# One fused convolution and expert block on one core: the second half's routing, its order and its split over three engines rewritten

## The chip, the core and the metric

The kernel runs on one core of a Trainium2 chip. The core has TensorE (matrix products into PSUM, weights loaded beside them), VectorE, ScalarE (activations), GpSimd (called POOL in the profile) and SyncE, which issues the DMAs. The engines run their own instruction lists in order and wait for each other on semaphores. The metric is the device time of one execution in microseconds; lower is better.

## The reference

The input x is (16, 32, 16, 16) in float32: 16 images, 32 channels, 256 pixels each. The block has two residual parts.

```python
x = x + conv(ln_c(x), ...)       # ln_c: normalised over the 32 channels of a pixel
t = to_tokens(x)                 # (16, 256, 32)
t = t + ffn(ln_t(t), ...)        # ln_t: normalised over the 32 numbers of a token
```

The convolution part forms, for each image, a 32 x 224 correlation of the image with its seven row-shifted copies, multiplies it by a 7-tap column convolution, and subtracts a dilated 3-tap row convolution of a rolled, scaled image. The expert part has 8 experts, of which each token takes two: router logits are `t @ router_w + router_b`, softmax, top two, their two probabilities scaled to sum to one; the output is the weighted sum of the two experts' `t @ expert_w + expert_b`. A tie in the top two goes to the lower expert.

## The kernel before, in words

**Tiling.** Partitions hold 4 images by 32 channels ("quads"); 16 images make 4 packs, packs 0 and 1 the first half, packs 2 and 3 the second. A pack has 256 tokens per image, in two tiles of 128; a half has 4 tiles, the kernel 8. An expert **unit** is one image: 16 units, four a pack, numbered by pack. A unit's products are 256 tokens by 8 experts by 32, one PSUM bank (128 x 512).

**First stage** (to about 23 us, and again for the second half to about 31 us): the convolution. TensorE multiplies the mixed weights (`mixed_weights`, L914), VectorE turns them (`m_turned`, L581), and TensorE applies the column taps (`column_taps`, L937). The sum with the row taps is `t1` of a pack: VectorE adds it for the first pack of a half (`first_pack`, L626), ScalarE copies it for the second (`second_pack`, L446).

**Routing of a half.** `small_products` (L960) gives a pack's centred tokens and raw logits in one bank. ScalarE squares (`square2`, L451), VectorE sums (`square_sums2`, L648), ScalarE makes the logarithm, the variance, the exponential and its square (`rstd_start2`, `rstd_square2`, L457 to L467), VectorE corrects by one Newton step (L656, L662). Then VectorE runs a list of small steps on 128 x 64 numbers (8 experts for 8 token groups): scaled logits, plus bias, maximum, difference, tie key, key maximum, first choice, mask, second maximum (`dtop`), equality, key, maximum, second choice. ScalarE makes `e` = exp(dtop) (`second_weight`, L472); VectorE makes `den` = 1 + e, its reciprocal `w1st`, the mixture `mix`, `w1r` = w1st times the reciprocal root, and `gater` = mix x w1r (L773). Each step is done for two streams, one a pack; the two alternate so that one fills the other's latency.

**Experts.** `expert_products(p)` (L1031) makes four units. Of each unit the products are multiplied by the gates, by one of two ways. VectorE does it straight from PSUM (`gate_products`, L779), or ScalarE copies the bank (`product_copy`, L477) and GpSimd multiplies the copy (L365). In the kernel before GpSimd has units 0 to 6, VectorE 7 to 15. A bank is free for a later unit when VectorE's product or ScalarE's copy is done. `expert_sum(h, t)` (L1051) adds the 8 gated expert parts of one tile by transposing matmuls into an output bank. For tiles 4 and 5 GpSimd first adds the parts in pairs (`pairs`, L372), so that four matmuls do instead of eight.

**Bias of the experts.** GpSimd makes `gate` = mix x w1st for the half (`gates`, L379), TensorE turns it by products with the identity, one per tile (`gates_turned`, L971), ScalarE copies the result (`gates_out`, L483), TensorE multiplies it with the biases (`bias`, L1000). `residual_out` (L1009) adds `t1`.

**Order.** All of it is written by hand at the end of each engine's block; an engine that waits holds up all that stands behind it. For the change these lists matter: VectorE (L840 to L853), GpSimd (L383 to L392), ScalarE (L491 to L513), TensorE (L1070 to L1102). VectorE copies the three finished output groups (`finish`, L785), SyncE sends each.

Of the kernel before, what the change touches and what calls it, by code (L numbers as in the profile page):

```python
# [5 lines left out]
def metaformer_block_kernel(nc, x, p2, p3, p4, w6, w7, router_w, router_b, expert_w, expert_b, out):  # L6
# [47 lines left out]
    POOL_UNITS = [0, 1, 2, 3, 4, 5, 6]  # L54
    VECTOR_UNITS = [v for v in range(N) if v not in POOL_UNITS]
    PAIR_TILES = [4, 5]

    SUM_ORDER = [0, 1, 2, 3, 4, 5, 6, 7]
    G_SCALE = float(S) ** -0.5 * float(CK) ** -0.5
# [9 lines left out]
    with ctx:  # L69
# [3 lines left out]
        def sem(name):  # L73
# [11 lines left out]
        eb_sb = sb("eb_sb", [QE, C])  # L85
        quad_of = sb("quad_of", [QE, QUADS])
        eb_bd = sb("eb_bd", [QE, 2 * QUADS, C])

# [14 lines left out]
        eps_t = sb("eps_t", [128, 1])  # L103

# [31 lines left out]
        lgr = sb("lgr", [128, HALVES, GQ, E])  # L136
        lg = sb("lg", [128, HALVES, GQ, E])
        top1 = sb("top1", [128, HALVES, GQ])
        lgd = sb("lgd", [128, HALVES, GQ, E])
# [3 lines left out]
        lgd2 = sb("lgd2", [128, HALVES, GQ, E])  # L143
        eq2 = sb("eq2", [128, HALVES, GQ, E])
        key2 = sb("key2", [128, HALVES, GQ, E])
        kmax2 = sb("kmax2", [128, HALVES, GQ])
        hot2 = sb("hot2", [128, HALVES, GQ, E])
# [5 lines left out]
        mix2 = sb("mix2", [128, HALVES, GQ, E])  # L153
# [3 lines left out]
        gt_tok = sb("gt_tok", [QE, HALVES, HC])  # L157
        p_copy = sb("p_copy", [128, len(POOL_UNITS), SH, E, C])
        gated = sb("gated", [128, HALVES * TH, E, QUADS, C])
        paired = sb("paired", [128, len(PAIR_TILES), E // 2, QUADS, C])  # L160
# [15 lines left out]
        ps_y = [bank[0], bank[1], bank[3]]  # L176
# [33 lines left out]
        s_ident2, s_quad, s_w6n, s_xt6 = (sem(n) for n in ("s_ident2", "s_quad", "s_w6n", "s_xt6"))  # L210
# [14 lines left out]
        s_sr, s_s2, s_sum, s_outsb = (sem(n) for n in ("s_sr", "s_s2", "s_sum", "s_outsb"))  # L225
# [22 lines left out]
        def last_stream(h):  # L248
            return [f for f, (half, _) in enumerate(STREAMS) if half == h][-1]

# [32 lines left out]
        def _(sp):  # L283
# [15 lines left out]
            sp.dma_start(eb_sb[:, :], expert_b.unsqueeze(0).broadcast_to([QUADS, E, C])).then_inc(d_eb, 16)  # L299
            for g, (p, n) in enumerate(Y_GROUPS):  # L300
                sp.wait_ge(s_outsb, g + 1)
                sp.dma_start(out_v[:, p:p + n, :], out_sb[:, p:p + n, :]).then_inc(d_out, 16)
# [3 lines left out]
        def _(pool):  # L306
# [5 lines left out]
            pool.memset(eps_t[:, :], EPS_T).then_inc(s_eps, 1)  # L312

# [29 lines left out]
            def bias_weights():  # L343
                pool.wait_ge(d_eb, 16)
                pool.wait_ge(s_quad, 1)
                for r in range(2):
                    pool.tensor_tensor(eb_bd[:, r * QUADS:(r + 1) * QUADS, :],
                                       eb_sb[:, :].rearrange("p (o c) -> p o c", o=1).broadcast_to([QE, QUADS, C]),
                                       quad_of[:, :].rearrange("p (n o) -> p n o", o=1).broadcast_to([QE, QUADS, C]),
                                       ALU.mult).then_inc(s_ebbd, 1)  # L350
# [16 lines left out]
            def pairs(tile):  # L367

                k = PAIR_TILES.index(tile)
                for n in range(QUADS):  # L370
                    wait_gated(pool, tile // SH * QUADS + n)
                pool.tensor_tensor(paired[:, k, :, :, :], gated[:, tile, 0:E // 2, :, :],  # L372
                                   gated[:, tile, E // 2:E, :, :], ALU.add).then_inc(s_s2, 1)

            def gates(h):

                pool.wait_ge(s_mix, last_stream(h) + 1)
                pool.wait_ge(s_w1st, last_stream(h) + 1)
# [16 lines left out]
        def _(act):  # L395
# [8 lines left out]
            def rstd_start1(g):  # L404

                b0, b1 = blocks_of(g)
                act.wait_ge(s_eps, 2)
# [46 lines left out]
            def rstd_start2(f):  # L454
                h, g = stream_groups(f)
                act.wait_ge(s_ss2, sum(len(banks) for _, banks in STREAMS[:f + 1]))
                act.activation(ln2[:, h, g], ss2[:, h, g], ACT.Ln, bias=eps_t[:, :], scale=1.0 / C).then_inc(s_ln2, 1)  # L457

                act.activation(var2[:, h, g], ss2[:, h, g], ACT.Identity, bias=eps_t[:, :],
                               scale=1.0 / C).then_inc(s_var2, 1)  # L460
                act.wait_ge(s_ln2, f + 1)
                act.activation(y2[:, h, g], ln2[:, h, g], ACT.Exp, scale=-0.5).then_inc(s_y2, 1)

            def rstd_square2(f):
                h, g = stream_groups(f)
                act.wait_ge(s_y2, f + 1)
                act.activation(n2a[:, h, g], y2[:, h, g], ACT.Square).then_inc(s_n2a, 1)  # L467

            def second_weight(f):
                h, g = stream_groups(f)  # L470
                act.wait_ge(s_dtop, f + 1)
                act.activation(e2[:, h, g], dtop[:, h, g], ACT.Exp).then_inc(s_e2, 1)  # L472
# [34 lines left out]
            for unit in (0, 1, 2, 3, 4, 5):  # L507
                product_copy(unit)
# [620 lines left out]
```

## Time and profile before

| | us |
|---|---|
| median of two runs | 64.01 (63.79 and 64.23) |
| the profiled execution | 64.76 |
| its span, first to last instruction | 62.6 |

| engine | busy us | share of the span |
|---|---|---|
| TensorE, products | 50.4 | 80% |
| VectorE | 42.6 | 68% |
| ScalarE | 17.6 | 28% |
| GpSimd | 19.8 | 32% |

All times in the rows are from the start of the span. The time of an execution is longer than its span by what lies around it, here 2.2 us. "Line engine operation out<-in" names an instruction by the tiles that it writes and reads. "x2" means two instructions merged into a row, and the duration is from the first one's start to the last one's end. "[0.47 <-ACT n2a L467]" says that the engine sat idle for 0.47 us before the row and what ended that. The granted clock is a share of 2.4 GHz.

### The profile page before, as it was taken

What the parts mean: (1) busy time and instruction counts of PE and PEld (TensorE: products, weight loads), DVE (VectorE), ACT (ScalarE), POOL (GpSimd) and SP (SyncE); (2) the same over time, 40 slices, a digit from 0 to 9 for tenths busy, and PEclk for the clock granted to TensorE, in tenths of its full rate; (3) what the DMA queues carried; (4) which work ended last, traced back from release to release, by engine and by line L of the source; (5) the groups of instructions that cost most, each with busy time, mean ns of one, the idle gap of its engine ahead of it and who ended that gap; (6) DMA issues with size and microseconds to landing.
All of it is one profiled execution on the core that took longest, in us unless ns stands there. A gap on an engine that the chain in (4) does not pass through costs nothing.

```text
span 62.6 us, 1790 instructions
## 1 busy us (share of the span) xinstructions
PE 50.4 (80%) x694; PEld 38.4 (61%) x694; DVE 42.6 (68%) x141; ACT 17.6 (28%) x57; POOL 19.8 (32%) x47
## 2 busy tenths in 40 slices
PE   0999769969998999559999399099959799778930
PEld 0975358848885879348585184099625496356910
DVE  0026899899988930469998499999209994990220
ACT  5207263823022011670263985100043000021000
POOL 5820124509980000000000099991005301940000
PEclk9999999999999999999999965555569999999999
DMA  0763222200000000000000000000000000003122
GB/s 0 189 175 60 39 52 52 75 14 0 10 0 0 10 0 0 0 0 16 0 0 0 5 0 0 0 10 0 0 0 0 0 0 0 5 0 133 34 84 84
DMA packets 3386, 1.64 MB, mean 26 GB/s; under 512 B 2002, under 2 KB 3378, under 8 KB 3378
## 3 DMA queue, kind: packets, MB, share of 16 engines
q1 hardware_dynamic: 3378, 1.54, 9.5%
q8 instruction: 5, 0.08, 0.5%
q14 instruction: 3, 0.02, 0.1%
HBM read 1.01 MB, written 0.52 MB: 24 GB/s over the span
## 4 chain that ended last, share of the span: by engine, by line
PE 56%; DVE 18%; ACT 11%; POOL 6%; issue 5%; POOLq 0%; DVEq 0%
PE bank L880 12%; PE bank L1051 11%; PE bank L1031 6%; PE bank L914 5%; PE bank L937 5%; PE bank L971 5%; PE bank L1000 4%; DVE gated L779 3%; PE bank L1059 3%; ACT p_copy L477 3%; POOL paired L372 2%; ACT gt_tok L483 2%; PE bank L960 2%; PE bank L860 2%; POOL gated L365 2%
## 5 line engine op out<-in xcount | busy, mean ns | idle before, releaser
L365 POOL TENSOR_TENSOR gated<-p_copy,gater 128x512 f32<-128x512 f32 x7 | 7.2, 1045 | 22.6 <-ACT p_copy L477 22.6
L1051 PE MATMUL bank<-ident,gated 128*128 128x128 f32 x48 | 7.5, 323 | 2.1 <-POOL gated L365 1.6
L1051 PEld LDWEIGHTS bank<-ident,gated 128*128 128x128 f32 x48 | 6.8, 170 | 3.2 <-POOL gated L365 2.3
L880 PE MATMUL bank<-z_tok,xn_tok 32*32 32x192 f32 (+3 forms) x256 | 7.7, 309 | 0.7 <-POOL z_tok L332 0.7
L1031 PE MATMUL bank<-we,t 32*128 32x256 f32 x64 | 7.1, 456 | 1.0 <-ACT p_copy L477 1.0
L880 PEld LDWEIGHTS bank<-z_tok,xn_tok 32*32 32x32 f32 x256 | 6.6, 104 | 2.0 <-DVE xn_tok L568 1.1
L937 PE MATMUL bank<-xn,m_t 32*32 32x240 f32 (+3 forms) x224 | 5.9, 353 | 1.7 <-DVE m_t L581 1.7
L1031 PEld LDWEIGHTS bank<-we,t 32*128 32x128 f32 x64 | 4.5, 208 | 2.8 <-issue 2.6
L937 PEld LDWEIGHTS bank<-xn,m_t 32*32 32x32 f32 x224 | 4.4, 103 | 2.9 <-DVE m_t L581 2.2
L779 DVE TENSOR_TENSOR gated<-bank,gater 128x512 f32<-128x512 f32 x9 | 5.6, 678 | 0.9 <-PE bank L1031 0.9
L483 ACT ACTIVATE gt_tok<-bank 32x512 f32<-32x512 f32 x2 | 1.2, 586 | 15.3 <-PE bank L971 15.3
L477 ACT ACTIVATE p_copy<-bank 128x512 f32<-128x512 f32 x7 | 3.7, 590 | 0.9 <-PE bank L1031 0.9
L785 DVE COPY out_sb<-bank 128x256 f32<-128x256 f32 (+1 forms) x3 | 1.5, 510 | 3.3 <-PE bank L1051 3.3
L372 POOL TENSOR_TENSOR paired<-gated 128x512 f32<-128x512 f32 x2 | 2.5, 1267 | 3.7 <-DVE gated L779 3.7
L338 POOL TENSOR_TENSOR q_sb<-xn,p_sb 128x240 f32<-128x240 f32 x4 | 2.8, 702 | 2.4 <-DVE xn L575 2.4
L1059 PE MATMUL bank<-ident 128*128 128x128 f32 x10 | 2.3, 378 | 1.5 <-POOL ident L309 1.5
L914 PE MATMUL bank<-w_sb,gt_sb 128*128 128x224 f32 (+1 forms) x16 | 3.5, 359 | 0.0
L603 DVE SCALAR_TENSOR_TENSOR xt<-q_sb,w_neg,xt 128x416 f32<-128x416 f32 x4 | 3.4, 838 | 0.1
L648 DVE TENSOR_REDUCE ss<-sq 128x8 f32<-128x256 f32 x4 | 1.6, 416 | 2.7 <-ACT sq L451 2.6
L1059 PEld LDWEIGHTS bank<-ident 128*128 128x128 f32 x10 | 2.0, 273 | 2.3 <-POOL ident L309 1.5
L1000 PE MATMUL bank<-gt_tok,eb_bd 32*128 32x256 f32 x8 | 2.3, 400 | 1.4 <-ACT gt_tok L483 1.4
L529 DVE STREAM_TRANSPOSE xc_tok<-bank 128x256 f32<-128x256 f32 (+1 forms) x3 | 1.6, 520 | 2.6 <-PE bank L860 2.6
(89 smaller groups left out, 86.5 us busy)
## 6 DMA issues: line engine op xcount, KB each, us to landing
x_sb<-in_x_dram SPq DMA_DIRECT2D x2, 128.0 KB, 2.1
x_sb<-in_x_dram SPq DMA_DIRECT2D x1, 256.0 KB, 2.9
out_dram<-out_sb SPq DMA_DIRECT2D x1, 256.0 KB, 2.2
out_dram<-out_sb SPq DMA_DIRECT2D x2, 128.0 KB, 1.7
wr_sb<-in_L_ffn_expert_w_dram SPq DMA_DIRECT2D x4, 32.0 KB
p_sb<-in_L_conv_p_dram SPq DMA_DIRECT2D x1, 128.0 KB
w_sb<-in_L_conv_w_dram SPq DMA_DIRECT2D x1, 112.0 KB
w_sb<-in_L_conv_w_dram SPq DMA_DIRECT2D x1, 84.0 KB
```

The source lines that it names most:

```text
L365: pool.tensor_tensor(unit_slot(unit), p_copy[:, k, :, :, :], unit_gates(unit), ALU.mult).then_inc(s_srp, 1)
L372: pool.tensor_tensor(paired[:, k, :, :, :], gated[:, tile, 0:E // 2, :, :], gated[:, tile, E // 2:E, :, :], ALU.add).then_inc(s_s2, 1)
L477: act.activation(p_copy[:, k, :, :, :], product_bank(unit)[:, :].rearrange("p (t e c) -> p t e c", e=E, c=C), ACT.Copy).then_inc(s_pcopy, 1)
L603: ins = dve.scalar_tensor_tensor(acc, q_sb[:, p0:p1, o0 + off:o1 + off, :].rearrange("p i y w -> p i (y w)"), w6_neg[:, j:j + 1], x_sb[:, ...
L779: dve.tensor_tensor(unit_slot(unit), product_bank(unit)[:, :].rearrange("p (t e c) -> p t e c", e=E, c=C), unit_gates(unit), ALU.mult).the ...
L880: ins = pe.matmul(ps_g[p][slot * C:(slot + 1) * C, k0 * C:k1 * C], xn_tok[rows, p * BLOCKS + b, :], z_tok[rows, b0:b0 + k1 - k0, :].rearra ...
L914: ins = pe.matmul(ps_m[:, i * TAPS * C:(i + 1) * TAPS * C], gt_sb[0:KC[a], h, a, i, :, :].rearrange("m n c -> m (n c)"), w7_sb[0:KC[a], a, :],
L937: ins = pe.matmul(ps_conv[p][slot * C:(slot + 1) * C, 0:S] .rearrange("p (y w) -> p y w", w=W)[:, :, w0:w1], m_t[rows, h, p % PH, d, :], x ...
L1000: pe.matmul(ps_y[g][:, col:col + S], eb_bd[:, turn(p):turn(p) + QUADS, :].rearrange("p n c -> p (n c)"), gt_tok[:, h, token:token + S], st ...
L1031: ins = pe.matmul(product_bank(unit)[:, half * EC:(half + 1) * EC], t1[rows, p, half * TOK:(half + 1) * TOK], we[rows, :], start=True, sto ...
L1051: ins = pe.matmul(ps_y[g][:, col:col + TOK], part.rearrange("p n c -> p (n c)"), ident[:, :], start=first, stop=(tile == last_summed(g) an ...
L1059: pe.matmul(a_bank[:, 0:128], ident[:, :], ident[:, :], start=True, stop=True)
```

## The change

The functions before the second stage are untouched. What is changed:

- **VectorE's order.** `m_turned(1)` comes ahead of the two square sums of the first half. `first_pack(1)` comes after six routing steps, not eight. Units 0 and 1 are multiplied by VectorE, between the square sums and the Newton step of the second half; units 9 to 15 follow the routing.
- **Once a half in place of once a stream:** ScalarE's four instructions, the Newton step (`newton2`), `e`, `w1st` and `w1r`. `den` is made by ScalarE right behind `e`. Several routing tiles are written in place.
- **GpSimd** multiplies units 2 to 8: `gates(0)` first, then unit 2, then, once all scaled logits are read, units 3 to 6, `gates(1)`, units 7 and 8. The paired sums go; all eight tiles are summed from eight parts.
- **The gates are turned in one pass:** one 128 x 128 transposing matmul a half. The bias weights become a 128 x 4 x 128 table (`eb_unit`) with a block per tile, and the bias four products of 128 columns a half.
- **ScalarE:** copies 2 to 5, `gates_out(0)`, copies 6 to 8, `second_weight(1)`, `gates_out(1)`, and the copy of the first output group.
- **TensorE's order** from `expert_products(1)` on, and the banks: units 0 to 3 of every pack use banks 2 to 5; the third output group moves to bank 6.

The core of the diff (renamed tiles of the in-place steps and declarations left out):

```diff
-    POOL_UNITS = [0, 1, 2, 3, 4, 5, 6]
+    POOL_UNITS = [2, 3, 4, 5, 6, 7, 8]
...
-        ps_p = [[bank[2], bank[3], bank[4], bank[5]], [bank[6], bank[2], bank[3], bank[4]],
-                [bank[5], bank[6], bank[2], bank[3]], [bank[4], bank[5], bank[6], bank[2]]]
+        ps_p = [[bank[2 + n] for n in range(QUADS)] for _ in range(PACKS)]
...
-                for r in range(2):
-                    pool.tensor_tensor(eb_bd[:, r * QUADS:(r + 1) * QUADS, :],
...
+                pool.tensor_tensor(eb_unit[:, :, :, :].rearrange("p t n c -> p (t n) c"),
...
-            for unit in (0, 1):
-                gate_products(unit)
             gates(0)
-            gate_products(2)
-            gate_products(3)
-            for unit in (4, 5, 6):
+            gate_products(POOL_UNITS[0])
+
+            pool.wait_ge(s_rdsmall, PACKS)
+            for unit in POOL_UNITS[1:5]:
                 gate_products(unit)
             gates(1)
-            pairs(4)
-            pairs(5)
+            for unit in POOL_UNITS[5:]:
+                gate_products(unit)
...
+            def second_weight(h):
+                act.wait_ge(s_dtop, PH * (h + 1))
+                act.activation(e2[:, h, :], dtop[:, h, :], ACT.Exp).then_inc(s_e2, 1)
+                act.wait_ge(s_e2, h + 1)
+                act.activation(den[:, h, :], e2[:, h, :], ACT.Identity, bias=one[:, :]).then_inc(s_den, 1)
...
-            for unit in (0, 1, 2, 3, 4, 5):
+            for unit in POOL_UNITS[:4]:
                 product_copy(unit)
             gates_out(0)
-            second_weight(2)
-            second_weight(3)
-            product_copy(6)
+            for unit in POOL_UNITS[4:]:
+                product_copy(unit)
+            second_weight(1)
             gates_out(1)
+            finish(0)
...
+            def newton2(h):
+                dve.wait_ge(s_n2a, h + 1)
+                dve.wait_ge(s_var2, h + 1)
+                dve.scalar_tensor_tensor(n2b[:, h, :], n2a[:, h, :], -0.5, var2[:, h, :],
+                                         ALU.mult, ALU.mult).then_inc(s_rstd2, 1)
+                dve.wait_ge(s_rstd2, 2 * h + 1)
+                dve.scalar_tensor_tensor(rstd2[:, h, :], n2b[:, h, :], 1.5, y2[:, h, :],
+                                         ALU.add, ALU.mult).then_inc(s_rstd2, 1)
...
             first_pack(0)
+            m_turned(1)
             square_sums2(0)
             square_sums2(1)
-            m_turned(1)
-            gate_steps_of((0, 1), 0, 10)
+            newton2(0)
+            in_step(0, scaled_logits, logits, largest, below_largest, first_keys, first_key)
             first_pack(1)
-            gate_steps_of((0, 1), 10, 21)
+            in_step(0, first_choice, without_first, second_largest, second_equals, second_keys, second_key,
+                    second_choice, mixed_second)
+            first_weights(0)
+            in_step(0, mixed)
+            scaled_weights(0)
+            in_step(0, scaled_gates)
             square_sums2(2)
             square_sums2(3)
-            gate_steps_of((2, 3), 0, 21)
-            for unit in VECTOR_UNITS:
+            gate_products(0)
+            gate_products(1)
+            newton2(1)
+            in_step(1, scaled_logits, logits, largest, below_largest, first_keys, first_key, first_choice,
+                    without_first, second_largest, second_equals, second_keys, second_key, second_choice,
+                    mixed_second)
+            first_weights(1)
+            in_step(1, mixed)
+            scaled_weights(1)
+            in_step(1, scaled_gates)
+            for unit in VECTOR_UNITS[2:]:
                 gate_products(unit)
...
-                for t in range(TH):
-                    ins = pe.matmul(ps_gate[h][0:QE, t * TOK:(t + 1) * TOK],
-                                    gate[:, h, t, :, :].rearrange("p n e -> p (n e)"), ident[:, :],
-                                    start=True, stop=True)
-                ins.then_inc(s_gtg, 1)
+                pe.transpose(ps_gate[h][:, 0:TOK], gate[:, h, :, :, :].rearrange("p t n e -> p (t n e)"),
+                             ident[:, :]).then_inc(s_gtg, 1)
...
             expert_products(1)
-            expert_sum(0, 0)
-            expert_sum(0, 1)
             gates_turned(0)
             bias(0)
             residual_out(2)
             expert_products(2)
+            expert_sum(0, 0)
+            expert_sum(0, 1)
+            expert_products(3)
+            gates_turned(1)
+            residual_out(3)
+            bias(1)
             expert_sum(0, 2)
             expert_sum(0, 3)
-            expert_products(3)
-            residual_out(3)
             expert_sum(1, 0)
-            gates_turned(1)
-            bias(1)
             expert_sum(1, 1)
             expert_sum(1, 2)
             expert_sum(1, 3)
```

## Rows read from the trace of the kernel before

**Rows 1.** Busy time per engine in one-microsecond windows, with TensorE's granted clock (PEclk).
```profile
36.00:37.00 1.00, 0.92 (x3) 0.76 (x4) 1.00 (x3) 1.00 (x3) 0.92 (x1) 0.71 0.00 0
...
46.00:47.00 1.00, 0.32 (x2) 0.15 (x2) 0.07 (x1) 0.79 (x4) 0.00 (x0) 0.67 0.00 0
```

**Rows 2.** Timeline of TensorE: start, duration, line, out<-in, count [idle before <-releaser].
```profile
23.13 1.68 PE L914 MATMUL bank<-w_sb,gt_sb 128*128 128x224 f32 x8
...
27.38 2.94 PE L937 MATMUL bank<-xn,m_t 32*32 32x256 f32 x112 [1.48 <-DVE m_t L581]
...
36.08 3.01 PE L1031 MATMUL bank<-we,t 32*128 32x256 f32 x14 [1.04 <-ACT p_copy L477]
...
40.68 3.65 PE L1051 MATMUL bank<-ident,gated 128*128 128x128 f32 x16 [1.58 <-POOL gated L365]
...
48.53 1.15 PE L1031 MATMUL bank<-we,t 32*128 32x256 f32 x16
...
50.19 1.94 PE L1051 MATMUL bank<-ident,gated 128*128 128x128 f32 x16 [0.51 <-DVE gated L779]
...
54.86 1.06 PE L971 MATMUL bank<-ident,gate 128*32 128x128 f32 x8
```

**Rows 3.** Timeline of VectorE, second half; a duration is that of the whole group.
```profile
26.68 0.64 DVE L581 STREAM_TRANSPOSE m_t<-bank 128x448 f32<-128x448 f32 x1
...
28.13 0.35 DVE L670 TENSOR_TENSOR lgr<-bank,rstd 128x64 f32<-128x64 f32 x2
...
30.43 0.42 DVE L626 TENSOR_TENSOR t<-bank,xt 128x256 f32<-128x256 f32 x1
...
33.45 0.74 DVE L648 TENSOR_REDUCE ss<-sq 128x8 f32<-128x256 f32 x2
...
36.03 1.20 DVE L678 TENSOR_TENSOR lg<-lgr,rb_sb 128x64 f32<-128x64 f32 x2
...
38.53 2.09 DVE L697 SCALAR_TENSOR_TENSOR key<-lgd,rev 128x64 f32<-128x64 f32 x2
...
40.54 0.33 DVE L703 TENSOR_REDUCE kmax<-key 128x8 f32<-128x64 f32 x2
...
40.80 1.83 DVE L708 TENSOR_TENSOR hot<-key,kmax 128x64 f32<-128x64 f32 x2
...
46.92 0.27 DVE L741 TENSOR_SCALAR den<-e 128x8 f32<-128x8 f32 x2 [2.70 <-ACT e L472]
...
47.55 1.18 DVE L761 TENSOR_TENSOR mix<-mix,hot 128x64 f32<-128x64 f32 x2
...
48.92 0.52 DVE L773 TENSOR_TENSOR gater<-mix,w1r 128x64 f32<-128x64 f32 x2
...
49.36 3.07 DVE L779 TENSOR_TENSOR gated<-bank,gater 128x512 f32<-128x512 f32 x5
...
60.10 0.42 DVE L785 COPY out_sb<-bank 128x256 f32<-128x256 f32 x1 [1.32 <-PE bank L1051]
```

**Rows 4.** Timeline of ScalarE, second half.
```profile
33.90 0.30 ACT L457 ACTIVATE ln<-ss,eps_t 128x8 f32<-128x8 f32 x1 [1.20 <-DVE ss L648]
...
34.52 0.21 ACT L467 ACTIVATE n2a<-y 128x8 f32<-128x8 f32 x1
...
35.36 2.04 ACT L477 ACTIVATE p_copy<-bank 128x512 f32<-128x512 f32 x4
...
46.21 0.59 ACT L483 ACTIVATE gt_tok<-bank 32x512 f32<-32x512 f32 x1 [6.81 <-PE bank L971]
```

**Rows 5.** Timeline of GpSimd: two early products, then the long run.
```profile
11.93 0.25 POOL L340 TENSOR_TENSOR q_sb<-xn,p_sb 128x16 f32<-128x16 f32 x1
...
15.62 0.70 POOL L340 TENSOR_TENSOR q_sb<-xn,p_sb 128x16 f32<-128x16 f32 x1
...
36.08 2.08 POOL L365 TENSOR_TENSOR gated<-p_copy,gater 128x512 f32<-128x512 f32 x2 [17.49 <-ACT p_copy L477]
...
38.49 4.05 POOL L365 TENSOR_TENSOR gated<-p_copy,gater 128x512 f32<-128x512 f32 x4
```

More of the change, by code:

```diff
@@ L312, in _ @@
             pool.memset(eps_t[:, :], EPS_T).then_inc(s_eps, 1)
+            pool.memset(one[:, :], 1.0).then_inc(s_eps, 1)
             pool.memset(centre_wr[:, 0:QUADS * C], 0.0).then_inc(zeroed_centre, 1)
@@ L828, in _, with in_step @@
             rows(1)
-            GATE_STEPS = [newton2a, newton2b, scaled_logits, logits, largest, below_largest,
-                          first_keys, first_key, first_choice, without_first, second_largest, second_equals, second_keys,
-                          second_key, second_choice, denominators, mixed_second, first_weights, mixed, scaled_weights,
-                          scaled_gates]
-            def gate_steps_of(streams, r0, r1):
-                for r in range(r0, r1):
-                    for f in streams:
-                        GATE_STEPS[r](f)
+            def in_step(h, *steps):
+                for step in steps:
+                    for f in (2 * h, 2 * h + 1):
+                        step(f)
             first_pack(0)
+            m_turned(1)
             square_sums2(0)
             square_sums2(1)
-            m_turned(1)
-            gate_steps_of((0, 1), 0, 10)
+            newton2(0)
+            in_step(0, scaled_logits, logits, largest, below_largest, first_keys, first_key)
             first_pack(1)
-            gate_steps_of((0, 1), 10, 21)
+            in_step(0, first_choice, without_first, second_largest, second_equals, second_keys, second_key,
[4 more added lines that the diff above has]
+            in_step(0, scaled_gates)
             square_sums2(2)
             square_sums2(3)
-            gate_steps_of((2, 3), 0, 21)
-            for unit in VECTOR_UNITS:
+            gate_products(0)
[9 more added lines that the diff above has]
+            for unit in VECTOR_UNITS[2:]:
                 gate_products(unit)
-            for g in range(len(Y_GROUPS)):
-                finish(g)
+            for g in Y_ORDER:
+                if g > 0:
+                    finish(g)
         @block.tensor
@@ L994, in bias @@
                 pe.wait_ge(s_gtok, h + 1)
-                pe.wait_ge(s_ebbd, 2)
-                for p in range(h * PH, (h + 1) * PH):
-                    g = y_group_of(p * SH)
-                    col, token = (p - Y_GROUPS[g][0]) * S, (p - h * PH) * S
-                    first = opens(g, range(p * SH, (p + 1) * SH))
-                    pe.matmul(ps_y[g][:, col:col + S],
-                              eb_bd[:, turn(p):turn(p) + QUADS, :].rearrange("p n c -> p (n c)"),
-                              gt_tok[:, h, token:token + S], start=first, stop=False)
+                pe.wait_ge(s_ebbd, 1)
+                for t in range(TH):
+                    tile = h * TH + t
+                    g = y_group_of(tile)
+                    col = (tile - Y_GROUPS[g][0] * SH) * TOK
+                    first = opens(g, [tile])
+                    pe.matmul(ps_y[g][:, col:col + TOK], eb_unit[:, t, :, :].rearrange("p n c -> p (n c)"),
+                              gt_tok[:, h, :], start=first, stop=False)
             def residual_out(p):
```

195 lines of the change are left out of this document (79 added, 116 removed).

## The prediction

> **What bounds the kernel now.** I read the chain of waits first, then the timelines engine by engine from 23 us on, then the granted clock in one-microsecond windows. The chain passes from engine to engine, so no busy share is the answer. The second half's routing on VectorE is: it begins about 33.5 us, its last gate stands at 49.44, and only then do the nine unit products begin [rows 3]. Its small instructions come to some 6 us; three things stretch it.
>
> First, GpSimd. From 36.08 to 42.54 its units 0 to 5 and one `gates` run back to back, 1.01 us a unit [rows 5]. In that time VectorE's instructions with two SBUF inputs stand: a pair that takes 0.35 us elsewhere takes 1.20, 2.09 or 1.83, while a maximum's pair (one input) takes 0.33 [rows 3]. A held instruction ends just after a GpSimd instruction ends, so one passes per GpSimd instruction. Unit 6 later stretches `mixed` from 0.35 to 1.18.
>
> Second, ScalarE's queue: `e` of this half stands behind `gates_out(0)`, which waits 6.81 us for TensorE's turn of the gates [rows 4]; VectorE idles 2.70 us for it [rows 3].
>
> Third, TensorE's clock. After 1.04 us of idleness the granted clock falls within 36 to 37 (mean 0.71) to 0.50, the 1.2 GHz level, and is back within 46 to 47 (mean 0.67): about 36.4 to 46.7 [rows 1]. Sixteen transposing matmuls take 3.65 us there and 1.94 at 2.4 GHz, 1.88 times as long [rows 2]. This feeds the second cause.
>
> **The change, part by part** (times on the old span).
>
> *The turn first.* The product that `m_turned(1)` turns ends at 24.81, but VectorE turns it at 26.68, behind two square sums; TensorE sits idle 1.48 us for it [rows 2, 3]. Moved ahead it runs 24.85 to 25.49; the square sums, which now wait for ScalarE's squares in that time, lose nothing. The column taps start at 25.90, where the idle time began, and end at 28.84.
>
> *Newton once a half; fewer steps before* `first_pack(1)`. Six routing steps instead of eight precede it, 0.56 us less by the 0.28 a pair that the eight from 28.13 to 30.43 needed, and one ScalarE chain for both streams gives the reciprocal root some 0.2 us sooner. So `t` of pack 2 is added at 29.65 instead of 30.43 [rows 3], and TensorE's work on it comes about 0.8 us sooner. The end is not set there: VectorE still owes the two steps. `den` leaves for ScalarE and two small pairs become single instructions: minus 0.3 us, an estimate from 0.17 for `den`'s pair and half of that for the others. `gates(0)` now starts right behind `mixed` and holds a `gater` instruction, as in the pair at 48.92 (0.52 against 0.35): plus 0.2. First-half gates end at about 33.3 instead of 33.45.
>
> *Units 0 and 1 on VectorE, in old idle time.* Square sums run 33.3 to 34.0. ScalarE needs 0.83 us from its first instruction on a square sum (33.90) to the end of `n2a` (34.73) [rows 4]: thus 34.9. Meanwhile two unit products at 0.61 (3.07 for five) [rows 3] run to 35.15, Newton's two steps to 35.5, `scaled_logits` to 35.9. That is when they ran before, though 1.2 us of work was put in, because VectorE used to wait there.
>
> *GpSimd's units 2 to 8.* Its first copy starts at 34.8 instead of 35.36 [rows 4], so unit 2 starts at 35.5 instead of 36.08, and five units run to 35.5 + 5 x 1.01 = 40.6 (copies 4 and 5 are there by 37.5, copy 6 by 38.4). VectorE is held as before, one instruction a unit: by 40.6 it has `logits`, `largest`, `below_largest` and half of `first_keys`. The old run ended at 42.54 with `first_choice` done. Gain 1.9, less 0.6 of steps still owed: 1.3 us. Units 7 and 8 come behind `gates(1)`, so no unit holds `mixed`: 0.83 gained.
>
> *Newton against unit 2.* Its second step issues at 35.35, unit 2 at 35.5. Which is held depends on which starts first: GpSimd's 16-column product takes 0.25 us alone, 0.70 beside VectorE's long instructions [rows 5]. Were unit 2 first, the step would stand to 36.5, and as GpSimd waits for `scaled_logits` before unit 3, the net price is 0.5 us. I take 0. The Trainium skill, "SBUF — State Buffer", section "Who interferes with whom", says issue order, not an operation's shape, decides who blocks; the rows agree, and by it a margin of 0.15 us is all that separates 0 from 0.5.
>
> *The wait for* `e`. It now stands behind copy 8, which needs unit 8 from `expert_products(2)`, which follows the turned gates, their copy, the bias and a residual. The turn is one transposing matmul (under 0.3 us; before, eight matmuls, 1.06 [rows 2]), so the copy ends near 37.9. The bias is again eight instructions of 128 columns, 1.06; a residual of half those columns 0.53; the products 1.15 [rows 2]. Times 1.88: bias 2.0, residual 1.0, five eighths of the products 1.35, so copy 8 runs 42.3 to 42.9, `e` to 43.1, `den` to 43.3. VectorE wants them from 42.85. Wait 0.3 instead of 2.70; none at 2.4 GHz.
>
> *Gates of the second half done:* 49.44 - 1.3 - 2.4 - 0.83 - 0.3 (`den` and the single instructions) = **44.6**. Units 9, 10 and 11 end at 45.2, 45.8, 46.5 and free their banks.
>
> *TensorE's order.* At 1.2 GHz `expert_products(2)` ends at 43.1, the sums of tiles 0 and 1 (3.65) at 46.75; `expert_products(3)`, at 2.4 GHz by then, at 47.9. Nothing waits after it: turn 0.15, residual 0.53, bias 1.06 (the gates' copy hides behind the residual), six tiles of 0.97 (half of the sixteen in 1.94) 5.8. Sum 7.55. Of that, 0.65 is eight more transposing matmuls, the price of dropping the pairs; it saves GpSimd alone. The last sum ends at **55.45**. Before, it ended at 60.07, where the last copy took over at 60.10 [rows 3], and the span 2.5 us later: new span 58.0.
>
> *Bias weights.* One GpSimd instruction of 128x512 replaces two small ones, beside VectorE's row taps. Bounds: nothing, and a unit's 1.01 if a tap is held behind it whole. I take 0, as the tap issues first. The small additions at the start (two reductions, one memset) lie under the wait for x; the output copy that moves to ScalarE ends long before the last.
>
> **Sum.** 62.6 - 58.0 = 4.6 us. The profiled execution took 64.76, so 60.15 in its own terms. The median of the runs shown is 64.01, 0.75 lower; I carry the difference over: **59.4 us**.
>
> **Rivals.**
> 1. *The clock stays at 2.4 GHz early.* The 1.48 us of idleness before 27.38 left it up, 1.04 before 36.08 did not [rows 1, 2], so a gap's length doesn't settle it. Against: between 33.5 and 36 TensorE gets only a few products, less than before. Then unit 11 (46.1) sets the end: products to 46.9, last sum 54.45, 58.4 us. Chance 0.18.
> 2. *The clock falls late.* With a fast early phase, the sums of tiles 0 and 1 end at 42.4 and TensorE waits for unit 9 till 45. If it falls there and 5.6 us of dense work run at 1.2 GHz (in the trace it came up 6 us after the sums at 40.68 began), 2.8 us are lost: last sum 57.3, 61.2 us. Chance 0.18.
> 3. *VectorE is held more than I count* (another instruction per unit, unit 2 ahead of Newton, the row tap held): 2 to 4 us more, 61.4 to 63.4. For: most of its steps have two SBUF inputs. Against: GpSimd is idle from 40.6 to `gates(1)`. Chance 0.10.
> 4. *Slower.* TensorE's new tail has no slack: 7.55 us, 14.2 at 1.2 GHz. If the clock falls at 36.4 and never returns, the products end at 48.9, the last sum at 63.1: 67.0 us. It makes the kernel 2% slower only if the low stretch lasts to about 59.4, 23 us against the 10.3 seen [rows 1]. Chance 0.05. The Trainium skill, "TensorE: Matmul & The Clock Gate", section "The HAM clock gate", tells of a gate seen stuck low for over 50 us; by that the time would be this rival's, but the stretch in the trace ended by itself.
>
> The forecast keeps 0.49.
>
> **Numbers.** The forecast's own spread is 0.8 us either way (Newton, tap, estimates of pairs). The range of 57.5 to 62.3 takes in rivals 1 and 2 and part of 3 and leaves out under 2 in 10. Within 2% is about what a measurement of this kernel can tell from no change: 62.73 to 65.29. Faster by more: the forecast, rivals 1 and 2 and part of 3, less a remainder for what I don't see: 0.86; same 0.08; slower 0.06.
>
> **What would show it.** Right: column taps of the second half without idle time for `m_t`; `t` of pack 2 near 29.7; five units on GpSimd from about 35.5 with held pairs beside them, then idleness until `gates(1)`; VectorE's wait for `e` under 0.5 us; its first late unit product near 44.6; TensorE without gaps in the last 7.5 us. Wrong: a long wait for `e` again; held pairs beyond 41; a granted clock of 0.50 in the last 8 us; TensorE waiting for units 12 to 15.

## The result, and the profile after

The changed kernel takes 62.23 us (61.62 to 63.39, median of 11 executions) against 64.22 before (10 executions). The ratio is 0.9672, 95% interval 0.9628 to 0.9717: 3.3% faster. The forecast was 59.4, so of 4.6 us expected 2.0 came. Executions of one kernel differ, among other things by when the clock falls; the intervals compare undisturbed ones alone, and as the profiles of the kernel before and of E1, E2, E9, E12, E13 and E14 come from longer ones, their stretches are read below and not their totals.

The page of the profiled execution (62.23 us), span and granted clock in 40 slices of 1.5 us:

```profile
span 60.3 us, 1776 instructions
...
PEclk9999999999999999999999999855999975599999
```

The clock falls twice now. Windows of one microsecond (the third figure from the end is the granted clock):

```profile
38.00:39.00 1.00, 0.52 (x3) 0.52 (x4) 1.00 (x4) 1.00 (x4) 1.00 (x3) 0.91 0.00 0
...
42.00:43.00 1.00, 1.00 (x15) 0.59 (x9) 1.00 (x10) 0.22 (x1) 0.00 (x0) 0.89 0.07 16
...
49.00:50.00 1.00, 1.00 (x4) 0.77 (x4) 1.00 (x3) 0.28 (x1) 0.00 (x0) 0.53 0.00 0
...
52.00:53.00 1.00, 1.00 (x9) 1.00 (x8) 0.00 (x0) 0.00 (x0) 0.00 (x0) 0.77 0.00 0
```

It stands at 1.2 GHz from about 38.8 to 42.2 and from 49.1 to 52.5, where [rows 1] had one stretch from 36.4 to 46.7. VectorE's timeline (start, duration, line, out<-in, count, idle time before and what ended it):

```profile
17.48 1.52 DVE L591 SCALAR_TENSOR_TENSOR xt<-q_sb,w_neg,xt 128x416 f32<-128x416 f32 x1
...
30.10 0.41 DVE L614 TENSOR_TENSOR t<-bank,xt 128x256 f32<-128x256 f32 x1
...
35.74 0.17 DVE L645 SCALAR_TENSOR_TENSOR rstd<-n2b,y 128x16 f32<-128x16 f32 x1
...
36.22 1.86 DVE L660 TENSOR_TENSOR lg<-lg,rb_sb 128x64 f32<-128x64 f32 x2
...
40.02 1.22 DVE L678 SCALAR_TENSOR_TENSOR key<-lg,rev 128x64 f32<-128x64 f32 x2
...
43.52 0.36 DVE L730 TENSOR_TENSOR key<-key,e 128x64 f32<-128x64 f32 x2 [0.17 <-ACT e L458]
...
44.51 1.38 DVE L745 TENSOR_TENSOR gater<-mix,w1r 128x64 f32<-128x64 f32 x2
...
45.81 1.87 DVE L751 TENSOR_TENSOR gated<-bank,gater 128x512 f32<-128x512 f32 x3
...
57.44 0.42 DVE L757 COPY out_sb<-bank 128x256 f32<-128x256 f32 x1 [1.32 <-PE bank L1026]
```

They answer to [rows 3]: `t` of pack 2 at 30.10 instead of 30.43; the held pairs `lg` (1.86) and `key` (1.22); a wait for `e` of 0.17 instead of 2.70; first late unit product at 45.81 instead of 49.36; last output copy at 57.44 instead of 60.10. Two rows were not in the sum. The third row tap at 17.48 takes 1.52 us; in the kernel before it took 0.87:

```profile
17.46 0.87 DVE L603 SCALAR_TENSOR_TENSOR xt<-q_sb,w_neg,xt 128x416 f32<-128x416 f32 x1
```

The last `gater` pair at 44.51 takes 1.38, where 0.52 was counted. GpSimd's timeline after the change shows what lies beside each:

```profile
17.51 1.04 POOL L347 TENSOR_TENSOR eb_unit<-eb_sb,unit_of 128x512 f32<-128x512 f32 x1
...
35.95 5.07 POOL L365 TENSOR_TENSOR gated<-p_copy,gater 128x512 f32<-128x512 f32 x5 [2.39 <-ACT p_copy L465]
...
44.40 0.41 POOL L371 TENSOR_TENSOR gate<-mix,w1st 128x128 f32<-128x128 f32 x1 [3.38 <-DVE mix L739]
...
44.76 2.05 POOL L365 TENSOR_TENSOR gated<-p_copy,gater 128x512 f32<-128x512 f32 x2
```

The 128x512 bias weights (17.51 to 18.55) lie on the tap, and unit 7, which follows `gates(1)` at once, on the last `gater` instruction until 45.8. TensorE's timeline, to be set against [rows 2]:

```profile
26.22 2.94 PE L922 MATMUL bank<-xn,m_t 32*32 32x256 f32 x112
...
46.63 2.29 PE L1011 MATMUL bank<-we,t 32*128 32x256 f32 x14 [1.36 <-DVE gated L751]
...
48.86 0.33 PE L955 MATMUL bank<-ident,gate 128*128 128x128 f32 x1
...
49.83 1.91 PE L983 MATMUL bank<-gt_tok,eb_unit 128*128 128x128 f32 x8
...
51.54 5.86 PE L1026 MATMUL bank<-ident,gated 128*128 128x128 f32 x48
```

The column taps of the second half have no idle time before them. The products of pack 3 wait 1.36 us for unit 9. From the turn (48.86) to the last sum (57.42) the tail takes 8.56 us; the bias at 49.83 takes 1.91 where 1.06 was counted, since the clock is down.

### The profile page after: what moved, and what is told of

Same layout as the page of the kernel before. It is cut to its first block, busy times and chain, and to the rows that moved or that the text cites. A ratio compares the mean times of both kernels' runs of the same rounds, so it can differ in the third digit from the quotient of the medians.

```text
span 60.3 us, 1776 instructions
## 1 busy us (share of the span) xinstructions
PE 49.4 (82%) x696; PEld 38.7 (64%) x696; DVE 41.5 (69%) x130; ACT 16.7 (28%) x50; POOL 17.3 (29%) x45
## 4 chain that ended last, share of the span: by engine, by line
PE 44%; DVE 36%; ACT 7%; issue 6%; POOL 1%; DVEq 0%; POOLq 0%; ACTq 0%
PE bank L1011 10%; PE bank L1026 9%; DVE xt L591 6%; PE bank L983 6%; PE bank L922 5%; PE bank L991 3%; PE bank L1034 3%; ACT p_copy L465 3%; DVE xn_tok L556 3%; PE bank L899 3%; DVE xc_tok L517 2%; DVE ss L527 2%; DVE gated L751 2%; DVE ss L636 2%; PE bank L945 2%
## 5 line engine op out<-in xcount | busy, mean ns | idle before, releaser
L1011 PE MATMUL bank<-we,t 32*128 32x256 f32 x64 | 8.2, 447 | 2.5 <-DVE gated L751 2.5
L1026 PEld LDWEIGHTS bank<-ident,gated 128*128 128x128 f32 x64 | 7.6, 148 | 0.3 <-issue 0.3
L371 POOL TENSOR_TENSOR gate<-mix,w1st 128x128 f32<-128x128 f32 x2 | 0.8, 408 | 18.0 <-DVE mix L739 18.0
L757 DVE COPY out_sb<-bank 128x256 f32<-128x256 f32 x2 | 0.8, 424 | 5.9 <-PE bank L1026 5.9
L983 PE MATMUL bank<-gt_tok,eb_unit 128*128 128x128 f32 x16 | 3.7, 407 | 0.7 <-ACT gt_tok L471 0.7
L983 PEld LDWEIGHTS bank<-gt_tok,eb_unit 128*128 128x128 f32 x16 | 3.4, 303 | 1.1 <-ACT gt_tok L471 1.1
L591 DVE SCALAR_TENSOR_TENSOR xt<-q_sb,w_neg,xt 128x416 f32<-128x416 f32 x4 | 4.0, 1001 | 0.1
L945 PE MATMUL bank<-centre_wr,t 128*128 128x160 f32 x16 | 2.6, 304 | 0.8 <-issue 0.8
L991 PE MATMUL bank<-t,ident 128*128 128x256 f32 x8 | 3.2, 513 | 0.0
```

The source lines that it names most:

```text
L591: ins = dve.scalar_tensor_tensor(acc, q_sb[:, p0:p1, o0 + off:o1 + off, :].rearrange("p i y w -> p i (y w)"), w6_neg[:, j:j + 1], x_sb[:, ...
L983: pe.matmul(ps_y[g][:, col:col + TOK], eb_unit[:, t, :, :].rearrange("p n c -> p (n c)"), gt_tok[:, h, :], start=first, stop=False)
L991: pe.matmul(ps_y[g][:, col:col + S], ident2[:, turn(p) * C:turn(p) * C + 128], t1[:, p, :], start=first, stop=False)
L1011: ins = pe.matmul(product_bank(unit)[:, half * EC:(half + 1) * EC], t1[rows, p, half * TOK:(half + 1) * TOK], we[rows, :], start=True, sto ...
L1026: ins = pe.matmul(ps_y[g][:, col:col + TOK], part.rearrange("p n c -> p (n c)"), ident[:, :], start=first, stop=(tile == last_summed(g) an ...
```

## The experiments

| run | edit to the changed kernel (E5, E6: to the one before) | median us | ratio to before, 95% interval |
|---|---|---|---|
| | as changed | 62.23 | 0.9672, 0.9628 to 0.9717 |
| E1 | bias weights later | 61.95 | 0.9657, 0.9603 to 0.9712 |
| E2 | unit 7 after `gater` | 60.44 | 0.9433, 0.9367 to 0.9500 |
| E3 | TensorE's gap filled, also between products | 62.75 | none |
| E4 | sums of tiles 0 and 1 first again | 65.43 | 0.9926, 0.9871 to 0.9982 |
| E5 | before + turn first | 63.77 | 0.9974, 0.9933 to 1.0015 |
| E6 | before + `e` first | 64.38 | 0.9949, 0.9890 to 1.0008 |
| E7 | E1 + E2 + `e` first | 59.36 | 0.9234, 0.9170 to 0.9298 |
| E8 | E1 + `e` first + tiles 2, 3 in the gap | 58.55 | 0.9103, 0.9042 to 0.9163 |
| E9 | `e` first | 62.09 | none |
| E10 | E1 + `e` first | 60.38 | 0.9354, 0.9283 to 0.9424 |
| E11 | E2 + `e` first | 59.81 | 0.9267, 0.9209 to 0.9326 |
| E12 | E1 + `e` first + units 4 to 8 after `gater` | 58.14 | 0.8911, 0.8819 to 0.9002 |
| E13 | the gap alone filled | 62.13 | 0.9656, 0.9592 to 0.9720 |
| E14 | E12 + fillers in TensorE's early gaps | 57.97 | 0.9075, 0.9026 to 0.9124 |

**E1, the row tap freed.**

```diff
             def bias_weights():
+                pool.wait_ge(s_t1[0], 1)
                 pool.wait_ge(d_eb, 16)
```

> The changed kernel with one edit: GpSimd makes the bias weights only after t of pack 0 is added (23.6 us), when VectorE is idle, not beside the third row tap. Theory A (the 128x512 product holds the third tap, 1.52 us instead of 0.87, and everything after it starts 0.4 us later): the tap takes 0.87 again, the first half's column taps start at 19.7 instead of 20.12, and the median falls by 0.4 us to about 61.8. Rival B (that delay is taken up by a later wait, as TensorE's order is what sets the end): the taps start at 19.7 but the median stays within 0.15 of 62.2.

Timeline of E1, VectorE:

```profile
17.46 0.65 DVE L592 SCALAR_TENSOR_TENSOR xt<-q_sb,w_neg,xt 128x416 f32<-128x416 f32 x1
...
35.15 0.16 DVE L643 SCALAR_TENSOR_TENSOR n2b<-n2a,var 128x16 f32<-128x16 f32 x1
...
44.17 0.36 DVE L731 TENSOR_TENSOR key<-key,e 128x64 f32<-128x64 f32 x2 [1.23 <-ACT e L459]
```

The tap takes 0.65 us and Newton's step starts at 35.15 instead of 35.55: the delay is real. But the median hardly moves. In this execution the clock fell at 36.1, and VectorE waits 1.23 us for `e`: the wait took the 0.4 back and more. That is a later wait, as rival B has it, though rival B had not named it; E9 to E11 follow it up.

**E2, unit 7 after the gates.**

```diff
             gates(1)
+            pool.wait_ge(s_gater, 2 * HALVES)
             for unit in POOL_UNITS[5:]:
```

> The changed kernel with one edit: GpSimd waits for all four gater results before its units 7 and 8. Theory A (unit 7 stands in the way of the last gater instruction, 44.80 to 45.85): gater ends at 45.0, unit 9 starts at 45.0 instead of 45.81, the last products end 0.8 us sooner, and the median falls by 0.8 us; by more if the shorter gap on TensorE spares the late fall of the clock. Rival B (TensorE's clock gives it back: the late stretch at 1.2 GHz falls in the tail whatever VectorE does): unit 9 starts at 45.0, but the median falls by under 0.3 us.

Timeline of E2:

```profile
44.60 0.36 DVE L731 TENSOR_TENSOR key<-key,e 128x64 f32<-128x64 f32 x2 [0.95 <-ACT e L459]
...
45.59 0.51 DVE L746 TENSOR_TENSOR gater<-mix,w1r 128x64 f32<-128x64 f32 x2
...
46.85 2.29 PE L1012 MATMUL bank<-we,t 32*128 32x256 f32 x14 [0.49 <-DVE gated L752]
...
50.76 5.40 PE L1027 MATMUL bank<-ident,gated 128*128 128x128 f32 x48
```

The `gater` pair takes 0.51, as expected. Here too `e` is waited for (0.95), so in this execution the gates come no sooner than in the change, 46.1 against 45.9, and the turn stands at 49.07, 0.2 us later. What it gains it gains in the tail, where the clock is up (six tiles in 5.40). The median falls by 1.8 us, more than the hold. The hold's own price is in E7 against E10.

**E4, the order on TensorE undone.**

```diff
+            expert_sum(0, 0)
+            expert_sum(0, 1)
             gates_turned(0)
             bias(0)
             residual_out(2)
             expert_products(2)
-            expert_sum(0, 0)
-            expert_sum(0, 1)
```

> The changed kernel with one part undone: the sums of tiles 0 and 1 stand ahead of the turn of the gates again, as in the kernel before. Theory A (ScalarE's e stands behind a copy that needs the products of pack 2; putting 1.9 to 3.6 us of sums ahead of them makes VectorE wait for e): VectorE's wait for e is 1.5 to 3.5 us instead of 0.17, its last gates stand at 47.5 to 49, and the median rises by 1.5 to 3 us to 63.7 to 65.2, most of the change's gain. Rival B (the order of the sums matters little, as TensorE has the same work in all and waits for unit 9 later): wait for e under 1 us, median up by under 0.6 us.

Timeline of E4:

```profile
44.00 0.36 DVE L730 TENSOR_TENSOR key<-key,e 128x64 f32<-128x64 f32 x2 [0.78 <-ACT e L458]
...
47.12 3.23 PE L1011 MATMUL bank<-we,t 32*128 32x256 f32 x14 [2.45 <-DVE gated L751]
```

The direction of theory A holds: the interval of the ratio lies above that of the change by more than 1.5 points, and the ratios, 0.9926 and 0.9672, differ by 1.6 us. Its size of the wait doesn't hold in this execution: 0.78 us, as the clock was up while the sums ran. Then it was down from 46 to 52.6. The ten executions lie between 63.14 and 67.01 us; the longest were not traced.

**E5 and E6, two parts put into the kernel before.**

```diff
             first_pack(0)
+            m_turned(1)
             square_sums2(0)
             square_sums2(1)
-            m_turned(1)
```

> The kernel before with one part of the change alone: the turn of the second half's weights ahead of the two square sums. Theory A (the end is set by VectorE's routing of the second half and what TensorE does after it, not by the column taps): TensorE's idle time of 1.48 us before the taps goes and the taps start at 25.9, but t of pack 2 stays near 30.4, as it stands behind eight routing steps, and the median stays within 0.3 us of 64.2. Rival B (the earlier taps are worth their 0.8 to 1.5 us): median 62.7 to 63.4.

```diff
-            gates_out(0)
             second_weight(2)
             second_weight(3)
+            gates_out(0)
             product_copy(6)
```

> The kernel before with one edit: on ScalarE the two exponentials e of the second half stand ahead of the copy of the turned gates. Theory A (both had to change, the wait for e and TensorE's order: once e comes early, the end is set by TensorE, which still has the sums of tiles 0 and 1, eight matmuls to turn the gates and the bias ahead of the products of pack 2): VectorE's wait for e falls from 2.70 to under 0.2 us and its gates stand at 47 or earlier, but the products of pack 2 still come at about 48.5, and the median falls by only 0.3 to 0.6 us to about 63.7. Rival B (the wait for e alone set the end): the median falls by 2 us or more to 62.2 or below, as much as the whole change.

Timeline of E5, then of E6:

```profile
25.81 2.94 PE L937 MATMUL bank<-xn,m_t 32*32 32x256 f32 x112
...
30.24 0.42 DVE L626 TENSOR_TENSOR t<-bank,xt 128x256 f32<-128x256 f32 x1
...
45.72 0.27 DVE L741 TENSOR_SCALAR den<-e 128x8 f32<-128x8 f32 x2 [1.70 <-ACT e L472]
```

```profile
45.25 0.36 DVE L773 TENSOR_TENSOR gater<-mix,w1r 128x64 f32<-128x64 f32 x2
...
45.53 0.68 DVE L779 TENSOR_TENSOR gated<-bank,gater 128x512 f32<-128x512 f32 x1
...
48.38 1.15 PE L1031 MATMUL bank<-we,t 32*128 32x256 f32 x16
...
49.62 2.48 DVE L779 TENSOR_TENSOR gated<-bank,gater 128x512 f32<-128x512 f32 x4 [3.40 <-PE bank L1031]
```

E5: the taps start at 25.81 without idle time, `t` of pack 2 at 30.24, and the time is the same within the interval. E6: the wait for `e` is gone and the gates stand at 45.6, 3.8 us sooner than before. The products of pack 2 still come at 48.38, VectorE sits idle 3.40 us for them, and the gain is 0.3 us or nothing. So neither the early turn nor the early `e` is the change's gain by itself; E4 shows what TensorE's order is worth in the changed kernel. That the early `e` pays only with that order is read from these rows; no run puts the order alone into the kernel before.

**E7, E9, E10, E11: the holds and the wait for** `e` **by themselves and together.** `e` first is

```diff
-            for unit in POOL_UNITS[4:]:
+            for unit in POOL_UNITS[4:6]:
                 product_copy(unit)
             second_weight(1)
+            product_copy(POOL_UNITS[6])
```

What was expected of E7, E9, E10 and E11, in this order:

> The changed kernel with three edits together: the bias weights made later, units 7 and 8 after the last gater, and on ScalarE the second half's e ahead of copy 8. Theory A (the shortfall lies in the held tap, the held gater, a wait for e that comes back whenever TensorE's clock falls early, and the late fall of the clock): the gates stand at 44.4 to 44.6 whatever the clock does, products of pack 3 end near 47.5, and the median is 59.2 to 60.4, below the run with units 7 and 8 alone (60.44). Rival B (what the tap and e give is taken by TensorE's clock): median 60.3 to 60.9.

> The changed kernel with one edit: on ScalarE the second half's e stands ahead of copy 8. Theory A (in executions in which the clock falls at 36 instead of 38.8, VectorE waits about 1 us for e, as in the runs with the tap freed and with unit 7 held back; where it falls later it waits 0.17): the wait is under 0.1 us in every execution, the gates still end near 45.7 as unit 7 holds the last one, and the median falls by 0.2 to 0.6 us to 61.6 to 62.0. Rival B (e costs nothing, the clock's fall costs the same elsewhere): 62.0 to 62.4.

> The changed kernel with the bias weights made later and e ahead of copy 8. Theory A (the freed tap is worth its 0.4 us once e no longer takes it back): gates near 45.3, median 0.4 us below the run with e alone. Rival B (the late fall of the clock takes it back): the same median as with e alone, within 0.15 us.

> The changed kernel with units 7 and 8 after the last gater and e ahead of copy 8; the tap is still held. Theory A (each hold is priced by itself): gates near 44.8, 0.4 us after the run with all three edits, and the median 59.8 (59.6 to 60.1) against 59.36 there. Rival B (the tap is hidden): median within 0.15 us of 59.36.

Timeline of E7, then one row each of E9, E10 and E11:

```profile
43.85 0.51 DVE L748 TENSOR_TENSOR gater<-mix,w1r 128x64 f32<-128x64 f32 x2
...
47.33 0.33 PE L958 MATMUL bank<-ident,gate 128*128 128x128 f32 x1
...
49.03 5.40 PE L1029 MATMUL bank<-ident,gated 128*128 128x128 f32 x48
```

```profile
46.37 3.24 PE L1012 MATMUL bank<-we,t 32*128 32x256 f32 x14 [2.20 <-DVE gated L752]
```

```profile
44.08 1.39 DVE L747 TENSOR_TENSOR gater<-mix,w1r 128x64 f32<-128x64 f32 x2
```

```profile
44.22 0.52 DVE L747 TENSOR_TENSOR gater<-mix,w1r 128x64 f32<-128x64 f32 x2
```

E7 measures 59.36: the time that was forecast, once three things that the forecast took at 0, 0 and 0.3 us are made free. That the two figures agree so closely is luck: E7's last sum ends at 54.43, 1.0 us before the 55.45 of the forecast, which makes up for what the last two points of the next section take away. Its gates end at 44.36, its tail takes 7.1 us (47.33 to 54.43).

Three terms can be priced by leaving one edit out: the held tap (E11 against E7) at 0.45 us in the median and 0.37 in the profile's end; unit 7's hold (E10 against E7) at 1.0 us, its `gater` pair at 1.39; the wait for `e` (E2 against E11, the tap held in both) at 0.6 us in the median. These runs were measured beside executions of the kernel before with medians of 64.19 to 64.5, and by the ratios to those the prices are 0.2 us (the intervals overlap), 0.8 and 1.1. E9's four executions lie between 60.52 and 63.0; in the one traced the clock was up until 46 and down until 52.5, and TensorE waited 2.20 us for unit 9. Whether `e` first gains by itself stays open. E1 alone gains nothing, and with `e` first beside it (E10) the median is 1.6 us below E1's, where `e` first beside E2 is worth 0.6. The parts don't add.

**E3 and E13, what brings the late fall of the clock.**

```diff
+            warm(7, bank[7])          # E13: warm(5, bank[7]), and no line below
             expert_products(3)
...
+                        if p == 3 and half == 0 and n > 1:
+                            warm(1, bank[7])
```

Expected of E3, then of E13:

> The changed kernel with nine products of the identity with itself put into TensorE's gap before and between the first products of pack 3, into a bank nobody reads then; they compute nothing that is used. Theory A (the gap of 45.3 to 46.6 and the sporadic products after it bring the late fall of the clock, 49.1 to 52.5, which costs the tail some 1.5 us): the clock stays at 1.00 from 47 on, the last 8.5 us after the products shrink to about 7.0, and the median falls by 1.2 to 1.5 us. Rival B (the tail of 8.5 us is the work itself, my 7.55 was too small for other reasons, or the fall comes anyway): median within 0.3 us of 62.2 or higher.

> The changed kernel with five products of the identity with itself (1.25 us at 2.4 GHz, used by nobody) in TensorE's gap ahead of the products of pack 3, and none between them. Theory A (the gap brings the late fall of the clock, which costs the tail 1.4 us): the clock stays at 1.00 after the products, which start when unit 9 frees its bank as before, the tail from the turn to the last sum is 7.1 us instead of 8.56, and the median falls by 1.0 to 1.4 us to about 61.0. Rival B (the late fall comes from the slow succession of the products themselves, or is not worth time): the clock falls at 49 as before, median within 0.3 of 62.2.

Timeline of E3, then windows of E13:

```profile
49.48 0.33 PE L955 MATMUL bank<-ident,gate 128*128 128x128 f32 x1
...
51.17 5.40 PE L1028 MATMUL bank<-ident,gated 128*128 128x128 f32 x48
```

```profile
49.00:50.00 1.00, 1.00 (x11) 0.64 (x9) 0.39 (x1) 0.00 (x0) 0.00 (x0) 0.99 0.00 0
...
50.00:51.00 1.00, 1.00 (x4) 0.77 (x4) 1.00 (x3) 0.28 (x1) 0.00 (x0) 0.50 0.00 0
```

E3 keeps the clock up: six tiles in 5.40, a tail of 7.1 us from 49.48 instead of 8.56, so 1.45 us of the tail is the clock. The turn behind the filled gap comes 0.6 us later than in the change, and its median shows no gain. E13 refutes theory A: with the gap itself filled, the clock falls at 50 all the same and the median stays. Rival B, the thin row of products that wait for units 9 to 11 one by one, fits both runs, but E2 and E10 have that row too and keep the clock. What decides it is left open.

**E8 and E12, where the time still lies.**

```diff
             expert_sum(0, 1)
+            expert_sum(0, 2)
+            expert_sum(0, 3)
             expert_products(3)
...
             bias(1)
-            expert_sum(0, 2)
-            expert_sum(0, 3)
```

(E8; unit 7 also goes ahead of `gates(1)`, unit 8 behind the last `gater`.)

> The changed kernel with the bias weights later, e ahead of copy 8, unit 7 ahead of the second half's gates on GpSimd (unit 8 after the last gater), and on TensorE the sums of tiles 2 and 3 ahead of the products of pack 3. Theory A (TensorE's tail after the products of pack 3 sets the end, so 1.9 us of sums moved into the gap ahead of them shorten it by that much, at a price of 0.6 to 0.9 us for one more unit that holds VectorE): gates at 45.1, the last products at 48.2, the tail 5.2 us, median about 57.7 (57.2 to 58.8). Rival B (the sums run into the gap's end and delay the products as much as they shorten the tail): median 59.5 or more.

```diff
-            for unit in POOL_UNITS[1:5]:
-                gate_products(unit)
+            gate_products(POOL_UNITS[1])
+            pool.wait_ge(s_gater, 2 * HALVES)
             gates(1)
-            for unit in POOL_UNITS[5:]:
+            for unit in POOL_UNITS[2:]:
```

(E12.)

> The changed kernel with the bias weights later, e ahead of copy 8, and on GpSimd only units 2 and 3 ahead of the last gater of the second half; the gates of that half and units 4 to 8 come after it. Theory A (each GpSimd unit beside the routing holds VectorE by some 0.8 to 1 us, so three units fewer are worth 2.4 us to the gates): gates end near 41.9 instead of 44.36; units 9 to 11 end by 43.8; then TensorE is the bound, with the products of pack 2 and the sums of tiles 0 and 1 ending at 44 to 45, and unit 8 is there by 47.5: median 57.9 to 58.7 against 59.36. Rival B (GpSimd's later units become the bound, as tiles 2 and 3 need units 4 to 7 and tile 4 needs unit 8): gates at 41.9, but TensorE waits in its tail for a GpSimd unit and the median is 59.0 or more.

Timeline of E8, then of E12:

```profile
39.65 2.09 DVE L681 SCALAR_TENSOR_TENSOR key<-lg,rev 128x64 f32<-128x64 f32 x2
...
42.16 3.71 PE L1029 MATMUL bank<-ident,gated 128*128 128x128 f32 x32
...
49.92 3.66 PE L1029 MATMUL bank<-ident,gated 128*128 128x128 f32 x32
```

```profile
38.14 0.35 DVE L680 SCALAR_TENSOR_TENSOR key<-lg,rev 128x64 f32<-128x64 f32 x2
...
41.50 0.36 DVE L747 TENSOR_TENSOR gater<-mix,w1r 128x64 f32<-128x64 f32 x2
...
43.46 1.89 DVE L753 TENSOR_TENSOR gated<-bank,gater 128x512 f32<-128x512 f32 x3 [1.60 <-PE bank L1013]
```

E8: a sixth unit holds `key` for 2.09, and the last six tiles have become four (3.66); 0.8 us better than E7, less than theory A's 1.7. E12: the `key` pair takes 0.35 when no unit runs beside it, the gates end at 41.86, 2.5 us before E7: three units, some 0.8 us each, and 0.15 for `gates(1)`, which also comes after the last `gater` pair (0.36 instead of 0.51). TensorE is then the bound (VectorE idles 1.60 us for its products). By the ratio it is the best kernel here, 10.9% below the one before.

> The kernel with only units 2 and 3 ahead of the last gater, and products of the identity with itself (used by nobody) in TensorE's gaps from 33.6 to 38.1: four ahead of the products of pack 1, three between them, two behind the turned gates. Theory A (there TensorE is the bound, and runs from 36 to 42.6 at 1.2 GHz because of those gaps): the granted clock stays at 1.00 from 36 on, VectorE's wait of 1.60 us for the products of pack 2 goes, the products of pack 3 start near 43 instead of 45.15, and the median falls by 1.3 to 2 us to 56.2 to 56.9. Rival B (the clock falls anyway, or GpSimd's units 7 and 8 become the bound): 57.5 or more.

The edit of E14 is that of E12 with `warm(4, bank[6])` ahead of `expert_products(1)`, one between each two of its units and two behind `gates_turned(0)`. Window of E14:

```profile
37.00:38.00 1.00, 1.00 (x4) 0.61 (x4) 1.00 (x5) 0.00 (x0) 0.59 (x1) 0.75 0.00 0
```

In this execution (60.48 us) the clock fell at 37.5 all the same, and the fillers then ran at 1.2 GHz themselves. But four of the seven executions, 57.76 to 57.97 us, show a mean granted clock of 0.998 to 1.0: there it stayed up, as theory A has it, and the 56.2 to 56.9 us that theory A made of that did not come. Either the early fall costs less than theory A held, or the fillers cost what its absence gives; these executions were not traced. The ratio is above that of E12.

## Why the prediction missed, point by point

The order of the work came as forecast; two holds that the sum took at nothing, a bound and the clock in the tail did not. The last sum ends at 57.42 instead of 55.45. Of these 1.97 us, 0.96 lie ahead of the turn (48.86 instead of 47.9) and 1.01 in the tail behind it (8.56 instead of 7.55).

- **The turn first, `t` of pack 2, units 0 and 1 in old idle time, five units of 1.01 us, Newton ahead of unit 2:** each as worked out, 0.4 us late. `t` at 30.10 for 29.65, Newton's second step at 35.74 and unit 2 at 35.95 for 35.35 and 35.5, five units 5.07 us. That the turn sets no end is E5.
- **Bias weights, "I take 0, as the tap issues first": failed.** The tap does start first, 17.48 against 17.51, and is held all the same: 1.52 us instead of 0.65 (E1). That costs 0.40 us for all that follows, inside the bounds given. The Trainium skill, "SBUF — State Buffer", section "Who interferes with whom", says that issue order decides who blocks; the order of the rows' starts did not tell who that was here. Why a lead of 0.03 us did not count, no run shows: it is not the GpSimd instruction before, since in E1 that one runs as long (until 17.53), the tap starts at 17.46 and takes 0.65.
- **"No unit holds** `mixed`**": true and beside the point.** Unit 7, put behind `gates(1)`, starts while the last `gater` is due. I had counted `gates(1)` as a hold and not what follows it. 0.87 us (1.38 against 0.51); E2, E10 and E7 show it.
- **Gates of the second half at 44.6:** measured 45.9, the sum of these two. They are holds of the kind that rival 3 names (the row tap stands in it), 1.27 us where it has 2 to 4.
- **The wait for** `e`**, 0.3: mis-sized.** It was 0.17 with the clock's fall at 38.8, but 1.23 and 0.95 where it fell near 36, which was the case that I forecast. The term that failed is the copy of the turned gates at 37.9: with the clock down near 36 the products of pack 1 take 3.23 us (E1) and 3.05 (E2), not the 2.36 that they take in the change, and the bias starts at 38.8 and 39.0.
- **The products of pack 3 at 47.9, bound by TensorE: the bound is VectorE.** Unit 11 ends at 47.68 instead of 46.5, the products at 48.9. As TensorE was thought busy until 47.9, only 0.96 of the 1.3 us reach the turn.
- **The tail, 7.55: mis-sized twice.** At 2.4 GHz it is 7.1 (E3, E7); with the clock down from 49.1 it is 8.56. That is rival 2, given 0.18, at half its price: a late fall, after an early one that was shorter than forecast.
- **The difference of 0.75 us carried from the profiled execution to the median** was not there: the profile after is the median itself. A likely reason, which no run isolates: the profiled execution of the kernel before was a long one, its clock down for 10.2 us. In E5, the same kernel but for the turn, the clock was down from 36.9 to 43.7 and the wait for `e` 1.70 us, so part of the 2.70 was not there to be saved in the median.
- **From the last sum to the time:** the span ends 0.3 us later behind the last copy's start than before (2.86 against 2.54), for a cause that no run shows, and 1.93 us lie outside the span, not 2.15. With the 1.97 and the 0.75 that makes the 2.8 us between 59.4 and 62.23.

## What to carry to other kernels

When work is moved to GpSimd, list what VectorE has due at each moment of its new place, also behind the instruction that was looked at; a unit that follows a small one at once holds what the small one let pass. Where three engines hand work around, removing one hold or wait alone may gain nothing (E1, E6) and two together 3% (E10), so an undone part is a price only beside the others. A wait that an engine owes to TensorE is as long as its clock makes it: put what doesn't need TensorE (here `e`) ahead of what does.

## What the runs showed of the hardware that was not expected

The granted clock fell in every profiled execution, first between 35.9 and 46.1, and came back in each; the longest low stretch is the 10.2 us of the kernel before, so the clock of rival 4 that never returns was not seen. Whether it fell again in the tail didn't follow from the length of TensorE's gap. It fell near 49 to 50 with a gap of 1.36 us (the change, E1) and with that gap filled (E13), and stayed with 0.49 and 0.28 (E2, E10). Fillers are no safe remedy: in E3 they kept it up in the tail, in E13 not, and with those of E14 it stayed up in four executions of seven, at no gain over E12.
